# The two ends of a chunked delta-rule scan: output bias on GpSimd, a second buffer for the last portion, a shorter middle stretch, another order at the start

## The diff under test

The bias is no longer a matmul: GpSimd adds it to x, chunk by chunk, once the chunk has been normalized in the front, and the products with `Wo` start their banks themselves. The last portion's query-state products go to a buffer of their own, so they wait for VectorE's use of that buffer in the portion before, and no longer for `qu_summed`. `out_coefs` of the portion before the last is moved into the last step. The middle stretch ends at step 208 in place of 224, and the last one has 48 steps in place of 32. At the start of the scan the second group of pair products stands ahead of the output tables.

```diff
-        wo, bo = sb("wo", [P, P]), sb("bo", [1, CHUNK])
+        wo, bo = sb("wo", [P, P]), sb("bo", [P, D])
+        qS_end = scratch[:, 0:HB * SW].rearrange("p (c d t g e) -> p c d t g e", c=CPH, g=2, d=DH, t=CS)
+        qS_in = lambda h: qS_end if h == HALVES - 1 else qS_of
-        STRETCHES = ((0, P), (P, T - 2 * HB), (T - 2 * HB, T))
+        STRETCHES = ((0, P), (P, T - 3 * HB), (T - 3 * HB, T))
...
             for k in range(SLICES):
-                for m in range(4):
-                    pe.matmul(bank[4 * k + m][:], ones[0:1, :], bo[:], start=True, stop=False)
                 pe.wait_ge(q.o_moved, 32 if k == 0 else 32 * len(STRETCHES))
...
-                        ins = pe.matmul(Y[:, j * P:(j + 1) * P], OT[...], wo[:], start=False, stop=(j == TPC - 1))
+                        ins = pe.matmul(Y[:, j * P:(j + 1) * P], OT[...], wo[:], start=True, stop=True)
...
+                if c == CPH - 1 and h == HALVES - 1:
+                    out_coefs(h - 1)
...
-            for h in range(HALVES - 2, HALVES):
-                out_coefs(h)
+            out_coefs(HALVES - 1)
...
             def output_products(h):
-                wait_for(g_, q.qu_summed, h)
+                wait_for(g_, q.qS_ready, h)
+                if h < HALVES - 1:
+                    wait_for(g_, q.qu_summed, h)
+                else:
+                    g_.wait_ge(q.u_ready, CPH * h)
...
                 g_.wait_ge(q.u_turned, h + 1)
+                wait_for(g_, q.qu_summed, h)
...
+            for m in range(CHUNKS):
+                g_.wait_ge(q.xn_ready, m + 1)
+                at = slice(m * TPC, (m + 1) * TPC)
+                nc.gpsimd.tensor_tensor(x[:, at], x[:, at], spread(bo[:], 1, TPC), ALU.add)
             g_.wait_ge(q.loaded, 16 * 3 * CHUNKS)
...
+                if h % 2 == 0 and h + 2 < HALVES:
+                    pair_products(h // 2 + 1)
                 if h == 0:
                     output_tables()
-                if h % 2 == 0 and h + 2 < HALVES:
-                    pair_products(h // 2 + 1)
```

More of the change, by code:

```diff
@@ L1462, in sum_qS @@
                 for d in range(DH):
-                    ins = pe.matmul(O_of[h % 2].rearrange("p c t x -> p c (t x)"), ident[:], qS_of[:, :, d].rearrange("p c t g e -> p c (t g e)"),
+                    ins = pe.matmul(O_of[h % 2].rearrange("p c t x -> p c (t x)"), ident[:], qS_in(h)[:, :, d].rearrange("p c t g e -> p c (t g e)"),
                                     start=(d == 0), stop=False)
@@ L1508, in delta_tensor @@
                     for j in range(TPC):
-                        ins = pe.matmul(Y[:, j * P:(j + 1) * P], OT[:, m * TPC + j, k * P:(k + 1) * P], wo[:], start=False, stop=(j == TPC - 1))
+                        ins = pe.matmul(Y[:, j * P:(j + 1) * P], OT[:, m * TPC + j, k * P:(k + 1) * P], wo[:], start=True, stop=True)
                     ins.then_inc(q.out_ready, 1)
@@ L1831, in output_products @@
                 slot = h * CPH % RING
-                nc.gpsimd.tensor_tensor(qS_of.rearrange("p c d t g e -> p (c d) t (g e)").rearrange("p x t (g e) -> p x t g e", g=2),
+                nc.gpsimd.tensor_tensor(qS_in(h).rearrange("p c d t g e -> p (c d) t (g e)").rearrange("p x t (g e) -> p x t g e", g=2),
                                         spread(q_half.rearrange("p c d t g -> p (c d) t g"), 4, DH),
@@ L2530, in layouts @@
         "taps": c(np.stack([chan(a[f"L1_attn_conv_{n}"]) for n in "qkv"], 1)),
-        "wo": c(chan(a["L1_attn_Wo"].T)), "bo": c(np.tile(a["L1_attn_bo"], TPC)[None]),
+        "wo": c(chan(a["L1_attn_Wo"].T)), "bo": c(np.tile(a["L1_attn_bo"], (P, 1))),
         "wq": padded(wl[:, 0:LD]), "wk": padded(wl[:, LD:2 * LD]), "wv": c(wl[:, 2 * LD:]),
```

## The program it belongs to

```python
x = x + 0.5 * _L0_ffn_ref(_layernorm(x), ...)
x = x + _L0_attn_ref(_layernorm(x), ...)
x = x + 0.5 * _L0_ffn_ref(_layernorm(x), ...)
x = x + 0.5 * _L1_ffn_ref(_layernorm(x), ...)
x = x + _L1_attn_ref(_layernorm(x), ...)      # this one
x = x + 0.5 * _L1_ffn_ref(_layernorm(x), ...)

def _L1_attn_ref(...):      # 16 sequences of 256 steps, 16 heads of 8
    q = _l2norm(_depthwise_conv_silu(silu(x @ Wq.T + bq), conv_q, n_))   # k alike, v without the norm
    a, bgate = sigmoid(x @ Wa.T + ba), sigmoid(x @ Wb.T + bb)
    def step(S, inp):
        Sk = einsum('bhde,bhe->bhd', S, kt)
        S_new = at * S - at * bt * outer(Sk, kt) + bt * outer(vt, kt)
        ot = einsum('bhd,bhde->bhe', qt, S_new)
        return (S_new, ot)
    _, O = scan(step, S0, (q, k, v, a, bgate))
    return O @ Wo.T + bo
```

## Baseline

| | |
|---|---|
| median of 3 runs | 1763.65 us (1762.45 to 1766.37) |
| profiled execution | 1763.92 us, span 1762.1 us |
| PE busy | 1425.2 us (81%) |
| DVE busy | 1133.4 us (64%) |
| ACT busy | 765.0 us (43%) |
| POOL busy | 834.5 us (47%) |
| chain that ended last | PE 63%, DVE 18%, POOL 7%, issue 6%, DMA 3%, ACT 2% |

### Profiler output for the unedited kernel

One profiled execution on the slowest core, in us unless ns is written; L12 is line 12 of the kernel. 1 busy time (PEld: TensorE's weight loads), 2 busy tenths in 40 slices (PEclk: granted clock), 3 DMA queues, 4 the chain that ended last, 5 costly groups with the idle time before them and its releaser, 6 DMA issues.

```text
span 1762.1 us, 23233 instructions
## 1 busy us (share of the span) xinstructions
PE 1425.2 (81%) x7122; PEld 1096.5 (62%) x7185; DVE 1133.4 (64%) x2843; ACT 765.0 (43%) x1625; POOL 834.5 (47%) x861
## 2 busy tenths in 40 slices
PE   4139949999999993894779899894677777799998
PEld 3038827676677673784557677452667665677776
DVE  7315546776667764453678886672799994666665
ACT  2127624444444441673556665452122221455654
POOL 3755572033331013455577765101787873255554
PEclk9999958899899896897899999896788887899999
DMA  9114210000000000332000000096000001000000
GB/s 354 53 58 112 83 51 13 1 25 25 25 22 16 1 13 24 90 103 68 19 23 14 20 4 1 22 186 103 0 1 1 24 25 43 6 7 12 6 12 13
DMA packets 85232, 73.91 MB, mean 42 GB/s; under 512 B 18111, under 2 KB 78915, under 8 KB 83588
## 3 DMA queue, kind: packets, MB, share of 16 engines
q1 hardware_dynamic: 76068, 55.59, 12.2%
q0 software_dynamic: 8192, 16.79, 3.3%
q10 hardware_dynamic: 864, 0.20, 0.1%
HBM read 37.43 MB, written 35.13 MB: 41 GB/s over the span
## 4 chain that ended last, share of the span: by engine, by line
PE 63%; DVE 18%; POOL 7%; issue 6%; DMA 3%; ACT 2%; another core or an unknown queue 1%; ACTq 0%; SPq 0%; POOLq 0%; DVEq 0%
PE bank L656 8%; PE bank L657 7%; PE bank L658 7%; PE bank L929 5%; PE bank L956 4%; POOL slots_in L2080 4%; DVE s_m_memory L1748 4%; PE bank L2270 3%; PE bank L2272 3%; PE bank L2271 3%; PE bank L940 3%; DVE s_scratch L1744 2%; PE bank L1413 2%; DVE s_scratch L1734 1%; PE bank L1388 1%
## 5 line engine op out<-in xcount | busy, mean ns | idle before, releaser
L370 POOL TENSOR_TENSOR s_h_low<-s_hf,s_h_high 128x512 fp32r<-128x512 f32 (+1 forms) x288 | 352.5, 1229 | 301.5 <-ACT s_h_high L366 301.0
L2080 POOL DMA_INDIRECT slots_in<-s_queries,s_to_slot x128 | 126.8, 990 | 364.8 <-DVE s_to_slot L2030 328.4
L594 ACT ACTIVATE s_ga<-bank 128x512 f32<-128x512 f32 x192 | 114.7, 598 | 188.8 <-PE bank L658 186.9
L366 ACT CAST s_h_high<-s_hf 128x512 fp32r<-128x512 f32 (+1 forms) x288 | 170.0, 590 | 29.1 <-DVE s_hf L2191 19.3
L1052 ACT ACTIVATE s_scratch<-bank,s_negm 128x128 f32<-128x128 f32 (+1 forms) x320 | 108.6, 409 | 161.4 <-DVE s_negm L1138 160.8
L656 PE MATMUL bank<-s_x_high,s_m_high 128*128 128x512 f32 x384 | 159.5, 415 | 0.0
L657 PE MATMUL bank<-s_x_low,s_m_high 128*128 128x512 f32 x384 | 155.3, 404 | 0.0
L658 PE MATMUL bank<-s_x_high,s_m_low 128*128 128x512 f32 x384 | 154.5, 402 | 0.0
L929 PE MATMUL bank<-s_scratch 128*128 128x512 f32 x224 | 133.3, 679 | 0.9 <-ACT s_scratch L1033 0.9
L1138 DVE TENSOR_REDUCE s_negm<-bank 128x2 f32<-128x512 f32 (+1 forms) x112 | 77.2, 689 | 58.2 <-PE bank L932 42.8
L1576 ACT ACTIVATE s_scratch<-s_m_memory,s_scratch 128x64 f32<-128x64 f32 x128 | 37.5, 340 | 173.7 <-DVE s_m_memory L1748 173.7
(11 more groups left out here) (325 smaller groups left out, 3581.7 us busy)
## 6 DMA issues: line engine op xcount, KB each, us to landing
s_qS<-slots_in SPq DMA_DIRECT2D x32, 256.0 KB, 3.1
slots_out<-s_ab_s SPq DMA_DIRECT2D x32, 256.0 KB, 2.4
slots_in<-s_hf SPq DMA_DIRECT2D x5, 1024.0 KB, 11.0
s_m_weights<-m_weights SPq DMA_DIRECT2D x3, 1024.0 KB, 13.0
s_m_weights<-m_weights SPq DMA_DIRECT2D x1, 2304.0 KB
s_x<-x SPq DMA_DIRECT2D x4, 512.0 KB, 10.6
slots_in<-s_queries,s_to_slot POOLq DMA_INDIRECT x128
s_qS<-slots_in SPq DMA_DIRECT2D x16, 128.0 KB, 2.4
```

The source lines that it names most:

```text
L366: return copy(high, whole)
L370: return eng.tensor_tensor(low, whole, high.bitcast(F32), ALU.subtract)
L594: nc.scalar.activation(ga[:, j % 2, :], A[j % 2][:], mix.func).then_inc(q.ga_ready, 1)
L2080: nc.gpsimd.indirect_dma_start(slots_in, bass.IndirectOffsetOnAxis(to_slot[:, t, k:k + 1], 0), xn_ring[:, m, t % TPC, :], None).then_inc(q ...
```

## Measured

| | before | after |
|---|---|---|
| median | 1763.49 us (4 runs, 1762.45 to 1766.37) | 1751.76 us (4 runs, 1749.20 to 1757.71) |
| profiled execution | 1763.92 us, span 1762.1 us | 1757.71 us, span 1755.9 us |
| POOL busy | 834.5 us | 844.2 us |

What follows compares the result with a forecast made beforehand. VectorE's state-to-state chain was taken to pace the scan, TensorE the output stage. The terms 1.4 + 2.3 + 10.7 - 1.5 = 12.9 us, of which 12.3 were kept, gave 1751.4 us, range 1748.0 to 1756.5.

Steps and rivals of the forecast that it cites:

- last portion: Last portion of the scan: with its own buffer GpSimd's large product waits only for its state, 2.3 us earlier.
- start of the scan: Start of the scan: pair products ahead of the output tables take off 1.4 us of TensorE's wait for GpSimd.
- end, 10.7 less 1.5: End of the layer: bias matmuls of 6.98 and 3.70 us fall away, 10.7 us, less 1.5 us waited for transfers.
- 0.6 us kept back: Whole sum: 12.3 of 12.9 us kept, allowing for added waits and VectorE's additions and statistics following TensorE more closely.
- the wait given back at the end: End: store and load end 7.1 us after the last output, the first slice after 5.6 us; 1.5 us are waited.
- mechanism of the stretches: End: the middle stretch's transfers start well before the last output and are out of the way; no separate size.
- GpSimd's additions in the front: Front: GpSimd's eight bias additions fall where it has nothing to do; no cost was put on them.
- The way to the other side: Last mixture: TensorE at 1.2 GHz for longer, some 60 more matmuls eat 12 us, 1766 us; no chance of its own.

## Afterwards

### Why the prediction of 1751.4 us was right, and where its terms were off

The main cause of the outcome is the end of the layer. There the outputs go through device memory in three stretches of time steps, a store and a load each, and TensorE multiplies them by `Wo` in two slices, the second of which needs the last load. The bias matmuls, 10.7 us of TensorE's path, were taken out, and the last stretch's store and load, which had run in their shadow, became the path: TensorE stands still for 5.05 us ahead of the second slice. With the matmuls put back alone, the stretch from the scan's start (GpSimd's first pair product) to the next layer's first transpose took 288.06 us in place of 281.35 us. So on top of the other parts they are worth 6.7 us, more than half of the 12.3 us by which that stretch fell (293.69 to 281.35 us). The ratios of the whole times bear this out: 0.9929 for the changed kernel and 0.9968 with the matmuls put back, 0.4% or about 7 us apart.

- The total. Forecast were 12.3 us and a time of 1751.4 us; the median moved by 11.7 us to 1751.76 us. That the total came so close is luck, because its terms erred to both sides: forecast 1.4 (start of the scan), 2.3 (last portion) and 9.2 us (end, 10.7 less 1.5) with 0.6 us kept back, measured inside the layer 2.75, 3.24 and 6.35 us.
- The term that failed is the wait given back at the end. It was forecast that store and load of the last 48 steps would end 7.1 us after the last output and that TensorE would wait 1.5 us. The second slice started 8.96 us after it, and TensorE waited 5.05 us. 1.9 us of the difference is the transfers: they were taken at 3.5 us a way, by adding a little to the 3.2 us of 32 steps, and took 4.9 and 4.0 us. The other 1.7 us is harmless: the first slice's product took 3.8 us and not 5.4 us and merely left TensorE waiting longer. That product got shorter with the last portion's own buffer; with the common buffer put back alone it took 5.44 us. The rest of the 2.85 us by which the end fell short of 9.2 us is the second slice's product (5.73 us for 5.47), the work of VectorE and ScalarE behind it (8.2 us for 7.7, about what the 0.6 us kept back stood for), and 0.2 us of rounding and of overlap between the rows that were added up.
- The page "DMA: Bandwidth & Descriptors" of the Trainium skill, section "Specifications", gives 512 B as the least transfer for line rate. This trace agrees in kind: around the end 8256 of 8258 packets were under 512 B, and 384 KB took 4.9 us to store where the 640 KB of the middle stretch took 4.4 us. No run changed the length of the pieces alone, so why the store of 192 B pieces took 4.9 us stays open.
- The mechanism of the stretches was right, that the middle one starts well before the last output and is out of the way. With the middle stretch alone back to step 224 all four transfers stood in a row, TensorE waited 8.93 us, and the layer lost 3.9 us.
- The two belong together. The bias change by itself, on the kernel before, brought 2.7 us; on top of the other parts it brings 6.7 us. Nor do the parts add up: taken back one at a time they cost 6.7 (bias), 3.9 (middle stretch), 3.1 (order at the start, up to the last state) and 1.9 us (buffer), 15.6 us together, where all of them brought 12.3 us.
- The start of the scan was forecast at 1.4 us, by the 1.48 us that TensorE idled for GpSimd. The scan got 2.75 us shorter, and with the output tables put ahead of the pair products again, alone, it got 3.1 us longer. The term left out how long the sums take once they start. They took 1.98 us at a granted clock of 1.00 in the four kernels with the pair products first, and 2.96, 3.04 and 3.73 us at 0.65, 0.63 and 0.50 in the three with the tables first. VectorE's own idle time, 2.51 us, was the better guide.
- In the last portion, from VectorE's last state to the last output, the large product of GpSimd starts 2.25 us earlier against that state, as forecast (2.3). The forecast let the sums behind it come earlier but not get shorter, and they took 5.35 us in place of 6.35 us. With the common buffer back alone the last output came 2.7 us later and the next layer 1.9 us later; the other 0.6 us of the 3.24 us weren't tested apart.
- GpSimd's additions in the front cost nothing that shows, as forecast. They take 1.27 us each, 8 of them, and GpSimd idles 39.06 us between the last of them and its next work. The front, from the layer's first transpose to the scan's start, took 99.1 to 100.8 us in the five kernels that have them and 100.16 and 100.19 us in the two that don't.
- The way to the other side, that the last mixture would run at the lower clock for longer, didn't come: from its first transpose to the end of the span it took 246.1 us before and after, at a mean granted clock of 0.98 in both. The 1766 us put on this rival didn't follow either: with the gain of 12.3 us eaten by 12 us the kernel would have stood at about 1763.4 us, where it was before.

What remains open: the layer's first transpose came at 1122.13 us in the profiled execution before and at 1129.22 us in the one after, and between 1121.54 and 1124.98 us in five others. The change isn't the reason, since four of these have its bias code too, but no run here says what is.

### What to carry to other kernels

When a piece of work is taken off the path that ended last, look up what ran in its shadow and how far behind it was: here transfers that ended 3.3 us before TensorE needed them held 10.7 us of removed matmuls to 2.7 us. With the middle stretch started earlier and the other parts of the change, the removal brought 6.7 us. Divide a chain of transfers so that all but the last is done before the last result comes, and take the last one's price from a transfer of its own shape, not from its bytes. A delay in front of TensorE is priced by the idle time of the engine that waits for its result (2.51 us here) and not by TensorE's own (1.48 us), since the work can both start later and take longer.

### What the runs showed of the hardware

Transfers in short pieces didn't go by their bytes. In the changed kernel the store of 48 steps (384 KB, pieces of 192 B) took 4.9 us and that of 80 steps (640 KB, pieces of 320 B) 4.4 us; in the kernel before, 32 steps (256 KB) took 3.2 us and 96 steps (768 KB) 4.4 us. It was so in all four kernels that divide the steps this way: 4.7 to 5.2 us for the 384 KB and 4.4 to 4.7 us for the 640 KB. The rows of the transfers, after and before (size, us from issue to landing):

```profile
by_channel_o<-s_m_memory SPq DMA_DIRECT2D x1, 640.0 KB, 4.4
s_m_memory<-by_channel_o SPq DMA_DIRECT2D x1, 640.0 KB, 4.2
by_channel_o<-s_m_memory SPq DMA_DIRECT2D x1, 384.0 KB, 4.9
s_m_memory<-by_channel_o SPq DMA_DIRECT2D x1, 384.0 KB, 4.0
```

```profile
by_channel_o<-s_m_memory SPq DMA_DIRECT2D x1, 768.0 KB, 4.4
s_m_memory<-by_channel_o SPq DMA_DIRECT2D x1, 768.0 KB, 4.6
by_channel_o<-s_m_memory SPq DMA_DIRECT2D x1, 256.0 KB, 3.2
s_m_memory<-by_channel_o SPq DMA_DIRECT2D x1, 256.0 KB, 3.0
```

The same instructions took other times by the granted clock that TensorE had. The first slice's 32 records took 3.81 us at a granted clock of 1.00 (2.4 GHz) and 5.44 us in the kernel with one buffer, where it was 0.72 on average. These rows are the stretches around that product in the changed kernel and in that one:

```profile
1487.00:1492.00 5.00, 3.76 (x32) 3.56 (x32) 3.68 (x12) 0.00 (x0) 0.00 (x0) 1.00 0.47 82
```

```profile
1485.00:1491.00 6.00, 5.44 (x32) 5.28 (x32) 2.94 (x9) 0.00 (x0) 0.00 (x0) 0.72 0.39 68
```

The page "TensorE: Matmul & The Clock Gate" of the Trainium skill, section "What's actually happening", says that throttled is the default state and activity releases it. The traces go with that where TensorE had paused in the last portion: its sums took 6.12 to 6.35 us in the three kernels in which it had idled 4.05 to 4.12 us, and 5.34 to 5.41 us in the four in which it had idled 2.14 to 2.25 us. The idle time right ahead doesn't tell all, though: the pair sums at the start of the scan took 3.73 us after 0.61 us of idling, and 2.96 and 3.04 us after 1.48 and 1.52 us. In the first of these the granted clock was 0.50 already in the work ahead of the pause.
